# Filler products on TensorE at the two joints of a four-stage kernel, and its zero fills spread among the expert loads

**Profiler page.** One profiled execution on the slowest core, in us unless ns is written; L12 is line 12 of the kernel. 1 busy time (PEld: TensorE's weight loads), 2 busy tenths in 40 slices (PEclk: granted clock), 3 DMA queues, 4 the chain that ended last, 5 costly groups with the idle time before them and its releaser, 6 DMA issues. The chain is left out here.

```text
span 448.5 us, 10448 instructions
## 1 busy us (share of the span) xinstructions
PE 400.5 (89%) x2779; PEld 322.4 (72%) x2779; DVE 338.3 (75%) x1346; ACT 245.1 (55%) x985; POOL 214.1 (48%) x241
## 2 busy tenths in 40 slices
PE   8989999999999179999999992588899999999985
PEld 3557676766665049999999991376778888887863
DVE  4577888888757328788777762489999999998973
ACT  1333333333321035555556661778689888877665
POOL 3011535454436505676655553223247677766540
PEclk9999999999989769999999997579999999999999
DMA  8589960010101842252222214200000000000000
GB/s 245 159 322 411 407 198 30 25 36 20 37 18 43 136 60 58 68 167 76 72 73 72 73 48 123 83 1 2 0 3 8 9 7 7 15 6 8 14 12 24
DMA packets 26819, 35.62 MB, mean 79 GB/s; under 512 B 4516, under 2 KB 20106, under 8 KB 26506
## 3 DMA queue, kind: packets, MB, share of 16 engines
q1 hardware_dynamic: 21194, 25.65, 17.9%
q0 software_dynamic: 3408, 7.41, 5.4%
q10 hardware_dynamic: 2160, 1.91, 2.0%
HBM read 25.53 MB, written 9.42 MB: 78 GB/s over the span
## 5 line engine op out<-in xcount | busy, mean ns | idle before, releaser
L809 PE MATMUL bank<-ident,wx 128*128 128x128 f32 x608 | 79.5, 278 | 17.6 <-ACT wx L609 12.8
L809 PEld LDWEIGHTS bank<-ident,wx 128*128 128x128 f32 x608 | 70.6, 144 | 30.5 <-issue 16.3
L518 ACT ACTIVATE rT<-bank,wbuf 128x128 f32<-128x128 f32 x220 | 62.9, 368 | 47.5 <-PE bank L669 46.7
L404 POOL DMA_INDIRECT said<-tiles_a,rows_y x55 | 60.7, 1104 | 50.6 <-DVE rows_y L1115 44.1
L669 PE MATMUL bank<-lower,onesb 128*128 128x512 bf16 x206 | 68.8, 410 | 10.1 <-ACT wqkv L505 7.9
L471 ACT ACTIVATE sT<-bank 128x16 f32<-128x16 f32 x128 | 23.6, 184 | 76.8 <-PE bank L669 76.8
L669 PEld LDWEIGHTS bank<-gs,wpk 128*128 128x128 f32 x256 | 38.9, 191 | 30.7 <-DVE gs L994 29.0
L669 PE MATMUL bank<-tiles_a,wbuf 128*128 128x128 f32 x440 | 59.7, 280 | 0.4 <-DVE tiles_a L1113 0.2
L669 PE MATMUL bank<-wbuf,rT 128*128 128x128 f32 x440 | 58.2, 275 | 0.3 <-ACT rT L518 0.3
L669 PE MATMUL bank<-gs,wpk 128*128 128x16 f32 x256 | 48.6, 265 | 8.0 <-DVE gs L994 2.4
L669 PEld LDWEIGHTS bank<-tiles_a,wbuf 128*128 128x128 f32 x440 | 54.8, 196 | 0.8 <-DVE tiles_a L1113 0.4
(11 more groups left out here) (224 smaller groups left out, 838.1 us busy)
## 6 DMA issues: line engine op xcount, KB each, us to landing
wx<-in_wx SPq DMA_DIRECT2D x1, 12336.0 KB, 35.8
xin<-lists SPq DMA_DIRECT2D x55, 64.5 KB
wx<-in_b SPq DMA_DIRECT2D x1, 1536.0 KB, 40.4
ctxT<-in_ctxT SPq DMA_DIRECT2D x1, 1024.0 KB, 8.7
res_dram<-x SPq DMA_DIRECT2D x16, 64.0 KB
x<-res_dram POOLq DMA_DIRECT2D x1, 1024.0 KB, 5.8
out<-x SPq DMA_DIRECT2D x16, 64.0 KB, 1.5
said<-tiles_a,rows_y POOLq DMA_INDIRECT x55
```

Source lines behind the costliest of these rows:

```text
L404: pool.indirect_dma_start(said[:, :], bass.IndirectOffsetOnAxis(ap=rows_y[:, o % 8:o % 8 + 1], axis=0), yS[:, o % 4, :], None).then_inc(st ...
L518: ins = s.activation(hT[:, j % 2, tcol(c)], bank[2 + j % 2][:, tcol(c)], ACT.Gelu, bias=wbuf[:, j % 3, W_B1 + c:W_B1 + c + 1])
L809: return nc.tensor.matmul(o, i, ident[:], start=start, stop=True, is_transpose=True, skip_group_check=True)
```

**Old kernel.**

- time, median of 3 (lowest to highest): 450.76 us (449.37 to 452.34)
- profiled execution: its time, its span: 451.05 us, 448.5 us
- busy TensorE / VectorE / ScalarE / GpSimd: 400.5 / 338.3 / 245.1 / 214.1 us
- experts' first transpose, last output product: 164.16 us, about 271.7 us
- last stage's first product on TensorE: 281.34 us

**Task.**

```python
x = x + recurrent_attn(layernorm(x), ctx, ctx)     # scan over 16 (batch) rows: gate, tanh, state
# top-2 of 24 experts, D=128, F=512
gate = layernorm(x) @ gate_w + gate_b
topk_val, topk_idx = lax.top_k(gate, 2)
combine = sum(one_hot(topk_idx, 24) * softmax(topk_val)[..., None], -2)
h = gelu(einsum('bsd,edf->besf', x, w1) + b1)
y = einsum('besf,efd->besd', h, w2) + b2
x = x + (einsum('bse,besd->bsd', combine, y) + x)
x = x + masked_softmax_attn(layernorm(x), ctx, lens)     # scores, softmax, tanh(concat @ W_out.T + b)
x = x + rms_attn_over_heads_then_dense_moe(layernorm(x)) # 16 heads of 8 per token, 8 dense experts
```

**Change tried.** Zero fills: SyncE and ScalarE issue two each and GpSimd six; SyncE issues the other 14 itself, two after each of list loads 3 to 9. Loads 2, 4 and 10 wait for the groups. A fill now writes its 128 rows from 32 partitions, four rows from each; the zeros lie in the room of `dec`, cleared by GpSimd after the scans that read `dec`. SyncE fetches two list rows ahead of the first load in place of four. ScalarE runs an Exp on one column behind its last Gelu. TensorE runs 42 fillers behind the experts, and in iterations 0 to 4 of the last stage two (0 to 2) or one (3, 4) behind each of its steps but the last.

```diff
-ZERO_AT = (0, 6, 15, 24)
+FILL_AT = (0, 2, 4, 10, NE)
+ZW = 4
...
-        zeros = sb("zeros", [P, LW])
-        dec = sb("dec", [P, 512])
+        dec_room = sb("dec", [P, ZW * LW])
+        dec = dec_room[:, 0:512]
+        zeros = dec_room[0:P // ZW, :]
...
-        def zero_fill(eng, g):
+        def zero_fill(eng, g, filled):
-            for e in range(ZERO_AT[g], ZERO_AT[g + 1]):
+            for e in range(FILL_AT[g], FILL_AT[g + 1]):
                 end = eng.value_load(endrow_i[0:1, e:e + 1], min_val=0, max_val=NE * CAP - P)
-                eng.dma_start(lists[bass.ds(end, P), :], zeros[:]).then_inc(st_zero[g], 16)
+                eng.dma_start(lists[bass.ds(end, P), :].rearrange("(p a) c -> p (a c)", a=ZW), zeros).then_inc(filled, 16)
...
             sp.wait_ge(tab_ok, 1)
-            row = [sp.value_load(tab[1:2, j:j + 1], ...) for j in range(4)]
-            sp.wait_ge(st_zero[0], 16 * (ZERO_AT[1] - ZERO_AT[0]))
+            row = [sp.value_load(tab[1:2, j:j + 1], ...) for j in range(2)]
+            sp.wait_ge(st_zero[0], 16 * FILL_AT[1])
             sp.wait_ge(scattered, 16 * 2 * TILES)
             for j in range(NT):
                 u = j % 4
+                if j >= 2:
+                    row_j = sp.value_load(tab[1:2, j:j + 1], ...)
+                else:
+                    row_j = row[j]
                 if j >= 4:
-                    row[u] = sp.value_load(tab[1:2, j:j + 1], ...)
                     sp.wait_ge(p_in, j - 3)
                     sp.wait_ge(rows_ok, j - 3)
-                for zg in range(1, ZG):
-                    if j == ZERO_AT[zg]:
-                        sp.wait_ge(st_zero[zg], 16 * (ZERO_AT[zg + 1] - ZERO_AT[zg]))
-                sp.dma_start(xin[:, u, :], lists[bass.ds(row[u], P), :]).then_inc(ld_in[u], 16)
+                if j == FILL_AT[1]:
+                    sp.wait_ge(st_zero[1], 16 * (FILL_AT[2] - FILL_AT[1]))
+                if j == FILL_AT[2]:
+                    sp.wait_ge(st_zero[2], 16 * (FILL_AT[3] - FILL_AT[2]))
+                if j == FILL_AT[3]:
+                    sp.wait_ge(st_zero[0], 16 * (FILL_AT[1] + NE - FILL_AT[3]))
+                sp.dma_start(xin[:, u, :], lists[bass.ds(row_j, P), :]).then_inc(ld_in[u], 16)
+                if 3 <= j < 10:
+                    for e in range(FILL_AT[3] + 2 * (j - 3), FILL_AT[3] + 2 * (j - 2)):
+                        end = sp.value_load(endrow_i[0:1, e:e + 1], min_val=0, max_val=NE * CAP - P)
+                        sp.dma_start(lists[bass.ds(end, P), :].rearrange("(p a) c -> p (a c)", a=ZW),
+                                     zeros).then_inc(st_zero[0], 16)
...
+                if j == 4:
+                    pool.wait_ge(rscan, 7)
+                    g.memset(zeros, 0.0).then_inc(k_filled, 1)
...
                 ins.then_inc(s_h, 1)
+            s.activation(ready[:], rmse[:], ACT.Exp)
...
             pe.wait_ge(cw2_ok, TILES)
+            keep_warm(42)
...
+            def fill(i):
+                if i < 5:
+                    keep_warm(2 if i < 3 else 1)
...
                     mm(bank[6][:, 0:128], xn3T[:, p, :], ctxT[:, tcol(t)]).then_inc(d_score, 1)
+                    fill(i)
...
                     mm(bank[5][:], h2T[:, p, :], we[:, g512(0)]).then_inc(d_weA, 1)
+                    fill(i)
```

More of the change, by code:

```diff
@@ L34 @@
 LW = D + 1
-ZG = len(ZERO_AT) - 1
+ZW = 4
 AHEAD, BEHIND = 3, 3
@@ L198, in build @@
         st_rows, st_res, ld_back = map(sem, ("st_rows", "st_res", "ld_back"))
-        st_zero = [sem(f"st_zero{g}") for g in range(ZG)]
+        st_zero = [sem(f"st_zero{g}") for g in range(3)]
         bq3, st_dram, ld_bq = map(sem, ("bq3", "st_dram", "ld_bq"))
@@ L321, in _ @@
                 sp.dma_start(res_dram[i * P:(i + 1) * P, :], x[:, i, :]).then_inc(st_res, 16)
+            sp.wait_ge(k_filled, 4)
             sp.wait_ge(endrow_ok, 1)
-            zero_fill(sp, 0)
+            zero_fill(sp, 0, st_zero[0])
             sp.wait_ge(tab_ok, 1)
-            row = [sp.value_load(tab[1:2, j:j + 1], min_val=0, max_val=NE * CAP - P) for j in range(4)]
-            sp.wait_ge(st_zero[0], 16 * (ZERO_AT[1] - ZERO_AT[0]))
+            row = [sp.value_load(tab[1:2, j:j + 1], min_val=0, max_val=NE * CAP - P) for j in range(2)]
+            sp.wait_ge(st_zero[0], 16 * FILL_AT[1])
             sp.wait_ge(scattered, 16 * 2 * TILES)
@@ L331, in _ @@
                 u = j % 4
+                if j >= 2:
+                    row_j = sp.value_load(tab[1:2, j:j + 1], min_val=0, max_val=NE * CAP - P)
+                else:
+                    row_j = row[j]
                 if j >= 4:
-                    row[u] = sp.value_load(tab[1:2, j:j + 1], min_val=0, max_val=NE * CAP - P)
                     sp.wait_ge(p_in, j - 3)
                     sp.wait_ge(rows_ok, j - 3)
-                for zg in range(1, ZG):
-                    if j == ZERO_AT[zg]:
-                        sp.wait_ge(st_zero[zg], 16 * (ZERO_AT[zg + 1] - ZERO_AT[zg]))
-                sp.dma_start(xin[:, u, :], lists[bass.ds(row[u], P), :]).then_inc(ld_in[u], 16)
+                if j == FILL_AT[1]:
[10 more added lines that the diff above has]
+                                     zeros).then_inc(st_zero[0], 16)
             for u in range(4):
@@ L393, in _ @@
                     g.tensor_tensor(x[:, i, :], x[:, i, :], xn[:, i, :], ALU.add).then_inc(res_ok, 1)
+            pool.wait_ge(k_filled, 4)
             pool.wait_ge(endrow_ok, 1)
-            zero_fill(pool, 2)
+            zero_fill(pool, 2, st_zero[2])
             pool.wait_ge(p_o, TILES)
@@ L497, in _ @@
                     s.activation(cw2[:, b, :], bank[3][:, 2 * P:3 * P], ACT.Copy).then_inc(s_v, 1)
+            act.wait_ge(k_filled, 4)
             act.wait_ge(endrow_ok, 1)
-            zero_fill(act, 1)
+            zero_fill(act, 1, st_zero[1])
             act.wait_ge(ld_d, 112)
@@ L944, in _ @@
             v.memset(onesb[:], 1.0)
-            v.memset(zeros[:], 0.0)
             v.memset(ones24[:], 1.0)
@@ L953, in _ @@
             v.memset(top3[0:3, :], 1.0)
-            decb = dec[:].rearrange("p (b t) -> p b t", b=B)
-            chain(v.memset(dec[:], 1.0))
+            decb = dec.rearrange("p (b t) -> p b t", b=B)
+            chain(v.memset(dec, 1.0))
             chain(v.memset(decb[:, :, 0:1], 0.0))
             dve.wait_ge(ld_cols, 16)
-            dec_ok = mark(v.tensor_scalar(dec[:], dec[:], col("decay"), None, ALU.mult))
+            dec_ok = mark(v.tensor_scalar(dec, dec, col("decay"), None, ALU.mult))
             v.tensor_scalar(col("gamma1"), col("gamma1"), (1.0 + RMS_EPS) ** -0.5, None, ALU.mult)
```

**Forecast.** The prediction took the experts' wait for zero rows, then SyncE's load queue, and TensorE's idle time and half clock around the last stage as bounds. Gains of 3.5 and 4 us gave 443.2 us, range 437.5 to 447.5.

**Outcome.** New time over old: 0.9893, so faster.

The changed kernel took 446.23 us (median of 5, 444.47 to 452.98) against 450.76 us: ratio 0.9893, 95% interval 0.9847 to 0.9940. The profiled execution of the changed kernel is the slowest of its five (452.98 us, span 451.3 us) and no part of the ratio: TensorE ran about 35 us of its stage one, 50 to 85 us, at half its clock.

A forecast was written before the change was run, and what follows sets the result against it.

The forecast's parts named there:

- the two joints: After routing, where experts wait for zero rows (likeliest 3.5 us), and between experts and final stage, where TensorE idles (4 us).
- The early start: After routing: fewer fills per early queue and a quarter of the packets let TensorE start near 154 us, 10 us earlier.
- The queue's turn: Expert loads: two fills and a load take about 3.4 us, seven times; tile 10 gains 2 to 5 us, likeliest 3.5.
- the second joint: Between experts and final stage: TensorE idles 9.58 us and returns at clock 0.50; fillers and early Exp gain 4 us.
- The way to no gain that was named: First ten expert tiles: load queue starves TensorE, its clock drops, fillers delay flips the chain waits for; then 450 us.
- The last stage: At full clock each of some four starting iterations saves 0.8 us, fillers cost a little; 4 us with the exposed Exp table.
- the table load: ScalarE's load of 1.28 us, of which about 1 us was taken to be exposed before the change.
- The fillers' number: Behind the experts: ten fillers take 2.32 us, so 42 take 9.7 us, just filling TensorE's idle time.

The follow-up runs named there:

- the first's alone: The changed kernel without the 42 fillers, the early Exp and the fillers inside iterations, so only the zero fills are redistributed; ratio 0.9983 (0.9947 to 1.0019).

**Why the prediction was right.**

The kernel became 1.07% faster (interval 0.6 to 1.5%), 446.23 us for 443.2 forecast (range 437.5 to 447.5). The main cause of so small a gain is that the expert stage gives back 8.6 of the 11.3 us that its earlier start wins (9.6 of 9.5 us, measured against another execution of the same unchanged stretches): the 14 zero fills moved between the list loads share SyncE's queue with them, and two fills and a load take 3.3 us where TensorE uses up a tile in 1.9. With four of these fills issued by GpSimd and the other ten by SyncE, one per load, the same stage took 110.6 us instead of 116.8, and the kernel 437.7 us (ratio 0.976, interval 0.969 to 0.983).

The mechanisms were forecast as they came out: the earlier start, the queue that gives most of it back, the clock at the last stage. The sizes were not: 7.5 us were forecast from the two joints (3.5 and 4), 4.8 measured (2.7 to 6.9). That the time fell well inside a range 10 us wide is in part luck.

- The early start. Forecast: the first load some 5.6 us after the list ends are known (151.3 us), the first transpose 8.3 us after them, 10 us earlier than before. Measured 5.2 and 7.1 us, so 11.3 us earlier. Two things moved: the queues hold fewer fills ahead of the first load, and a fill lands sooner. In the transfers of that stretch, the last column is us from issue to landing, before and after:

```profile
lists<-zeros ACTq DMA_DIRECT2D x9, 64.5 KB, 5.0
lists<-zeros POOLq DMA_DIRECT2D x9, 64.5 KB, 5.9
lists<-zeros SPq DMA_DIRECT2D x6, 64.5 KB, 4.5
```

```profile
lists<-dec POOLq DMA_DIRECT2D x6, 64.5 KB, 2.2
lists<-dec ACTq DMA_DIRECT2D x2, 64.5 KB, 1.7
```

 How much of this is the quarter of the packets and how much the smaller number in flight was not separated. The Trainium skill, "DMA: Bandwidth & Descriptors", section "Anatomy of one DMA — SWDGE (gpsimd) path", puts a fixed cost of about 2.0 us on a transfer on that path, most of it the receipt of the write; by it, as an estimate, little would be left to win on a fill. The 2.2 us of GpSimd's fills agree.

- The queue's turn. Forecast 3.4 us, seven times, with tile 10 gaining 2 to 5 us, likeliest 3.5. Measured 3.3 us, and from the cast of the list ends to tile 10's transpose 34.5 us in place of 37.3: 2.8 us. With the zero fills' part of the change alone the clock stayed at 1.00 through these turns and the stage took 116.4 us, so it is the queue and not the clock. But the 2.8 us rest on one execution of the kernel before. With the second joint's part alone (the fillers around the last stage and the early Exp), whose zero fills are those of the kernel before, the same way took 34.5 us as well, and the zero fills' part timed alone gained 0.8 us (from 2.4 gained to 0.9 lost). So the price of a turn was right, and the gain that is left of the early start was mis-sized: 3.5 us forecast, 0.8 timed. The wait before the first tile, taken from one trace (18.47 us), is 1.8 us shorter in the other.

- The way to no gain that was named, TensorE starved until its clock drops: in the changed kernel's trace it dropped for a few microseconds (0.57 from 183 to 186 us, 0.86 to 189), and with the zero fills' part alone it did not, though TensorE was busy only 2.94 of 5 us there. Where it did cost was one execution with one fill after each of 14 loads: there one load met a 1 MB reload, TensorE stood 2.9 us, the clock fell (0.50 from 199 to 202 us), and the stage took 118.8 us; with the reload later 113.0. The Trainium skill, "TensorE: Matmul & The Clock Gate", section "HAM oscillation — how this bites in real kernels", has a loop that waits some 3 to 5 us for a transfer before each tile and starts every tile cold. No run here has turns with waits as long: with the zero fills' part alone six waits of 0.7 to 1.9 us, one in nearly every turn of some 3.3 us, left the clock at 1.00.

- The last stage. Forecast 4 us: 0.8 us in each of four iterations, about 1 us for the table load, less what the inner fillers cost. Measured 3.25 us in the span, and 2.2 us (0.2 to 4.2) with this part timed alone. This term was mis-sized too. The step in which tanh is added to x, counted from the stage's first product, came at 5.23, 8.73, 13.23 and 18.49 us for the first four sequences, and at 6.31, 10.11, 15.44 and 21.00 before: 1.08 us are won by the first sequence, then 0.30, 0.83 and 0.30. The rows of that step for the first sequence, before and after:

```profile
287.65 0.29 DVE L1305 TENSOR_TENSOR x<-x,wx 128x128 f32<-128x128 f32 x1 [0.86 <-ACT wx L581]
```

```profile
292.62 0.29 DVE L1345 TENSOR_TENSOR x<-x,wx 128x128 f32<-128x128 f32 x1 [0.89 <-ACT wx L600]
```

 Of the first 1.08 us some 0.6 are the table load, where about 1 was forecast: before, VectorE's step ahead of the first exponential was over at 283.27 us and the load at 283.88.

```profile
282.98 0.29 DVE L1292 CUSTOM_DVE_ANT_0 wx<-bank,sT 128x128 f32<-128x128 f32 x1 [1.96 <-PE bank L669]
```

 That leaves 0.5, 0.30, 0.83 and 0.30 us for the clock, where 0.8 was forecast four times; only the iteration that brings the first wide products of q, k and v gains it. The rest of each chain lies with ScalarE, VectorE and GpSimd, whose steps TensorE's clock does not shorten (ScalarE's copy behind the first product takes 0.28 us in both traces); I took TensorE's durations for the chain's.

- The fillers' number. Forecast 9.7 us for 42; measured 9.23, ending 0.69 us before the first product. The fillers inside the iterations hold the clock: without them it was 0.60 in the window from 290 us, some 3 us behind the first product, and then 0.50, and the last stage of that trace took 166.2 us in place of 163.9, about a microsecond less than before the change (167.2). The times do not show it: the ratio was 0.991 (0.987 to 0.995) without them and 0.989 with them.

The two parts together: with the second joint's part alone the ratio was 0.995, with the first's alone 0.998 (interval to 1.002), with both 0.989. The two alone multiply to 0.993, inside the interval of the whole (0.985 to 0.994) but at its end. The whole was timed against few executions of the kernel before, at 450.76 us; against the 449.33 us that 25 others took, 446.23 us is 0.7% less. Whether the gain is over 1% stays open.

**What to carry to other kernels.**

Work moved off a start belongs on a queue that has slack per turn of the loop behind it: count operations per turn times the queue's time for one (1.1 us here with a row fetched into a register, of which only 0.37 us show as issue), and compare with the time of one tile. A prefetch that has lost its lead also has no answer to the next burst of transfers (one load took 4.9 us behind a 1 MB reload), so let it regain the lead before one. Fillers hold TensorE's clock only as long as they go on: the 42 before the last stage did not carry it through the sparse iterations behind, where it fell to 0.50 without fillers of their own. And before a wait is counted as a gain, read it in a second execution: here it was 18.5 us in one and 16.7 in the other.

**What the runs showed of the hardware that was not expected.**

TensorE kept its full clock through turns with waits of 1.2 to 1.9 us (busy 2.94 of 5 us) in the kernel with the zero fills' part alone, but in the changed kernel's trace the window behind a wait of 1.95 us shows 0.57 (183 to 186 us). And in that execution it ran at half clock for some 35 us of stage one (50 to 85 us), with fillers between the steps. The only changed instruction near is GpSimd's clearing of the zeros, 0.54 us at 47.68; with the same stage one and the moved fills on two queues the clock was 1.00 from 50 to 60 us, and with the second joint's part alone, whose stage one is unchanged, it was 0.50 from 120 to 130 us. A window in that stretch of the changed kernel, and the same window of the kernel before under it:

```profile
60.00:70.00 10.00, 10.00 (x45) 8.03 (x44) 5.85 (x38) 2.48 (x13) 3.33 (x5) 0.50 0.21 63
```

```profile
60.00:70.00 10.00, 9.40 (x62) 6.51 (x60) 8.22 (x51) 3.76 (x21) 5.82 (x8) 1.00 0.33 100
```

TensorE shows 100% busy there and does 45 products for 62. The cast of the list ends came at 154.28 us in that execution and at 146.34 us with the moved fills on two queues: 8 us, more than the change gains. Why the clock fell there is open.
